# Filler products on the query weights in front of full-array work in the cross attention of head size 8

## The chip, the cores and the metric

One core of one Trainium2 chip. The metric is device time in microseconds (us), the median of several executions; lower is better.

## The reference, cut to what matters

Two transformer blocks run over 64 sequences of 128 tokens, width 160. Each block has self attention, cross attention on 77 context tokens of width 96, and a gated feed-forward. The change acts in the cross attention of the first block: 20 heads of size 8.

```python
def _attn(x, ctx, wq, wk, wv, wo, bo, heads):      # heads = 20
    b, n, _ = x.shape
    j = ctx.shape[1]
    dh = wq.shape[1] // heads                      # 8
    scale = dh ** (-0.5)
    q = (x @ wq).reshape(b, n, heads, dh).transpose(0, 2, 1, 3)
    k = (ctx @ wk).reshape(b, j, heads, dh).transpose(0, 2, 1, 3)
    v = (ctx @ wv).reshape(b, j, heads, dh).transpose(0, 2, 1, 3)
    sim = jnp.einsum('bhid,bhjd->bhij', q, k) * scale
    a = jax.nn.softmax(sim, axis=-1)
    out = jnp.einsum('bhij,bhjd->bhid', a, v)
    out = out.transpose(0, 2, 1, 3).reshape(b, n, heads * dh)
    return out @ wo + bo
...
h2 = _ln(x, n2_g, n2_b)
x = _attn(h2, context, q2, k2, v2, o2_w, o2_b, heads) + x
```

## The kernel before

The stages run one after the other: self attention (tiles named a_), cross attention (c_) and feed-forward (f_) of the first block, then the same of the second. In the cross attention of the first block four sequences make a quad, and 16 quads are worked off in ten steps each (`s` from 0 to 9); a step handles two heads of the four sequences. Every step has on TensorE eight score products on 31 rows of the array, eight transposed score products on 32 rows, and 16 small products of values with probabilities. Beside these, each step has one or two other jobs: projections of the next quad (s 0 to 3), sums of the quad before last (s 1 and 3), transposes of the normalised tokens (s 4 and 6), output products (s 5 and 7), value projections (s 8 and 9). The order on TensorE is fixed by the program; each step's scores wait for VectorE's maxima of the step before, and its transposed scores wait for ScalarE's exponentials of the step before. float32 projections are split into products of fp32r parts, one array pass each.

Of the kernel before, what the change touches and what calls it, by code (L numbers as in the profile page):

```python
# [19 lines left out]
P = 128  # L20
SEQS, TOK, D = 64, 128, 160
# [12 lines left out]
QUADS = SEQS // (2 * PAIR)  # L34
STEPS = SEQS * GROUPS
QUAD = 4
QUNITS = GROUPS * GROUP // 2
# [4 lines left out]
def live(value, total):  # L42

    return not isinstance(value, int) or 0 <= value < total


def due(count):

    return not isinstance(count, int) or count > 0
# [33 lines left out]
class Norm:  # L83
# [87 lines left out]
    def tensor_transpose(self, e, n):  # L171
        nc = self.m.nc
        if due(n + 1):
            e.wait_ge(self.s_h, n + 1)
        if due(n * 2):
            e.wait_ge(self.s_y, n * 2)
        used, count = self.done_reading(n)
        if due(count):
            e.wait_ge(used, count)
        for part in range(2):  # L180
            for a in range(PAIR):
                last = nc.tensor.transpose(self.bank[:, part * PAIR * P + a * P: part * PAIR * P + (a + 1) * P],  # L182
                                           self.h[:, a, part * P:(part + 1) * P], self.m.ident[:])
        last.then_inc(self.s_hT, 1)
# [164 lines left out]
class QuadNorm:  # L349
# [74 lines left out]
        nc.gpsimd.tensor_tensor(m.xquad(seq), m.xquad(seq), self.params.out_bias[:].unsqueeze(1).broadcast_to([P, QUAD, D]),  # L424
                                ALU.add).then_inc(self.s_biased, 1)

    def tensor_transpose(self, e, n, part):
        nc = self.m.nc
        e.wait_ge(self.s_h, n + 1)
        for a in range(QUAD):  # L430
            last = nc.tensor.transpose(self.bank[:, a * P:(a + 1) * P], self.h[:, a, part * P:(part + 1) * P], self.m.ident[:])
        last.then_inc(self.s_hT, 1)
# [33 lines left out]
def attention_small(m, tag, cross, wo, context, params, weights, following):  # L466

    nc = m.nc
# [3 lines left out]
    HALF = D // 2  # L472
    SPREAD = 4
    ST_LAG, PV_LAG = 5, 6

    with ExitStack() as ctx:
        sb = lambda name, shape, dt=F32: ctx.enter_context(nc.sbuf_tensor(f"{tag}_{name}", shape, dt))
        sem = lambda name: m.semaphore(ctx, f"{tag}_{name}")
        bank = lambda name: ctx.enter_context(nc.psum_tensor(f"{tag}_{name}_bank", [P, 512], F32))
        banks2 = lambda name: ctx.enter_context(nc.psum_tensor(f"{tag}_{name}_banks", [P, 2, 512], F32))  # L480
        scores, scoresT, heads_bank = banks2("scores"), banks2("scoresT"), bank("heads")
        even_bank, odd_bank, max_bank = bank("even"), bank("odd"), bank("max")

        wparts = [[sb(f"w{i}_{part}", [P, D], F32R) for part in ("high", "low", "stack")] for i in range(3)]
        w_out = sb("w_out", [HALF, 2, D])
        norm = QuadNorm(m, ctx, tag, even_bank, params, weights)
# [61 lines left out]
        def projection_at(q, k):  # L548

            s, n = k % QUNITS, quad_of(q, k) + 1  # L550
            return (s, n, (k // QUNITS + 1) % 2) if s < 4 and live(n, QUADS) else None
# [216 lines left out]

        @block.tensor
        def _(pe):  # L770
            def scores_step(q, k):

                n, s, par, g, half = unit_of(q, k), k % QUNITS, k // QUNITS % 2, k % QUNITS // 2, k % 2
                if not live(n, UNITS):
                    return
                if due(n):
                    pe.wait_ge(s_negmax, n)
                if s < 2:
                    pe.wait_ge(s_stack[half], 16 * STACK_DMAS * (quad_of(q, k) + 1))
                for a in range(QUAD):  # L780
                    for jj in range(2):
                        rows = slice(32 * (2 * half + jj), 32 * (2 * half + jj) + 31)
                        last = nc.tensor.matmul(scores[:, jj, a * EVEN:(a + 1) * EVEN], q_stack[par][rows, g, a * P:(a + 1) * P],  # L783
                                                k_stack[par][rows, g, a * NK:a * NK + EVEN], start=True, stop=True)
                last.then_inc(s_scores, 1)
# [37 lines left out]
            def project(q, k):  # L823

                tile = projection_at(q, k)
                if not tile:
                    return
                t, n, par = tile
                half = t % 2
                cols = slice(half * HALF, (half + 1) * HALF)  # L830
                if t == 0:
                    pe.wait_ge(norm.s_split, n + 1)
                if t < 2 and due(n):
                    pe.wait_ge(s_v, 2 * n - 1 + t)
                if cross and t == 0:
                    pe.wait_ge(s_ctx_split, n + 1)
                if t >= 2:
                    pe.wait_ge(s_proj_split, 4 * n + t - 1)
                hh, hl, hs = norm.high[par][:], norm.low[par][:], norm.stack[par][0:STACK, :]
                out_bank = (even_bank, odd_bank)[half]  # L840
                wh, wl, ws = wparts[t // 2]
                if t >= 2 and cross:
                    pe.wait_ge(s_ctx_split, n + 1)
                    ch, cl = ctx_high[0:CTX_D, :], ctx_low[0:CTX_D, :]
                    last = products(nc, out_bank[0:HALF, 0:QUAD * NK],
                                    [(wh[0:CTX_D, cols], ch), (wh[0:CTX_D, cols], cl), (wl[0:CTX_D, cols], ch)])
                else:
                    last = products(nc, out_bank[0:HALF, :],
                                    [(wh[:, cols], hh), (wh[:, cols], hl), (wl[:, cols], hh), (ws[0:STACK, cols], hs)])
                last.then_inc(s_proj, 1)  # L850

            def step(q, k):
                s, local, ahead = k % QUNITS, k // QUNITS, quad_of(q, k) + 2
# [4 lines left out]
                if made:  # L858
                    g, par, order, n = made
# [8 lines left out]
                if spread:  # L868
                    half, n = spread
# [4 lines left out]
                    for b in range(2):  # L874
                        for r in range(2):
                            col = (2 * b + r) * P
                            last = nc.tensor.matmul(max_bank[0:HALF, col:col + P], m.select[0:HALF, b, 2 * half + r, :], sums[:],
                                                    start=True, stop=True)
                    last.then_inc(s_spread, 1)
                if s == 4 and live(ahead, QUADS):  # L880
                    if due(ahead):
                        pe.wait_ge(s_proj_split, 4 * (ahead - 1) + 3)
                    norm.tensor_transpose(pe, ahead, 0)
                if s == 6 and live(ahead, QUADS):
                    pe.wait_ge(norm.s_y, 2 * ahead + 1)
                    norm.tensor_transpose(pe, ahead, 1)
                values = values_at(q, k)
                if values:
                    c, n, par = values
                    if c == 0:  # L890
                        pe.wait_ge(norm.s_y, upto(2 * (n + 1) + 2, 2 * QUADS))
                        if isinstance(n, int) and n == QUADS - 1:
                            pe.wait_ge(s_proj_split, 4 * n + 3)
                    elif isinstance(n, int) and n < 3:
                        pe.wait_ge(s_proj_split, 4 * n + 4)
                    else:
                        pe.wait_ge(s_resid, 2 * (n - 3) + 2)
                    vh, vl, vs = wparts[2]
                    for i in range(2):
                        tok = slice((2 * c + i) * NK, (2 * c + i + 1) * NK)  # L900
                        place = (even_bank, odd_bank)[c][0:NK, i * D:(i + 1) * D]
                        if cross:
                            ch, cl = ctx_high[0:CTX_D, tok], ctx_low[0:CTX_D, tok]
                            last = products(nc, place, [(ch, vh[0:CTX_D, :]), (ch, vl[0:CTX_D, :]), (cl, vh[0:CTX_D, :])])
                        else:
                            hh, hl, hs = norm.high[par][:, tok], norm.low[par][:, tok], norm.stack[par][0:STACK, tok]
                            last = products(nc, place, [(hh, vh[:]), (hh, vl[:]), (hl, vh[:]), (hs, vs[0:STACK, :])])
                    last.then_inc(s_vproj, 1)
                result = result_at(q, k)
                if result:  # L910
                    c, n = result
                    if isinstance(n, int) and n == 0 and c == 0:
                        pe.wait_ge(s_wo_in, 16 * GROUP)
                    if c:
                        pe.wait_ge(s_resid, 2 * n + 1)
                    else:
                        pe.wait_ge(s_out, 2 * n + 2)
                        pe.wait_ge(s_proj_split, upto(4 * (n + 3) + 4, 4 * QUADS))
                        if isinstance(n, int) and n + 3 >= QUADS:
                            pe.wait_ge(s_resid, 2 * n)  # L920
                    for i in range(2):
                        tok = slice((2 * i + c) * P, (2 * i + c + 1) * P)
                        for half in range(2):
                            last = nc.tensor.matmul(odd_bank[:, i * D:(i + 1) * D], out[:, half, tok], w_out[:, half, :],
                                                    start=(half == 0), stop=(half == 1))
                    last.then_inc(s_y, 1)
# [10 lines left out]
            def prepare(k):  # L937
                if k == QUNITS - 1:
                    weights.wait_split(pe)

            run(pe, step, prepare)


# [682 lines left out]
```

## Time and profile before

| what | before |
| --- | --- |
| median of 3 runs | 4061.24 us (4060.48 to 4071.21) |
| the profiled execution: time, span | 4059.68 us, 4057.9 us |
| TensorE (PE) busy over the span | 3848.0 us (95%) |
| mean granted TensorE clock over the span | 0.896 |
| self attention, 25 to 486 us: granted clock | 0.91 |
| cross attention, 548 to 1146 us: PE, ScalarE (ACT), VectorE (DVE) busy | 596.28, 312.96, 245.17 us |

The granted clock is a share of full speed (2.4 GHz); its other level is half of it (1.2 GHz), and a value between them is a mean over the stretch. A busy PE is not PE at its peak: the same product is busy for longer at the lower clock.

### The profile page before, as it was taken

The numbers are of one execution on the slowest core, as the hardware profiler recorded it, in microseconds if no ns is written. First come the engines' busy times: TensorE is split into PE (matmuls) and PEld (weight loads), VectorE is DVE, ScalarE is ACT, GpSimd is POOL, SyncE is SP. The second block draws the span as 40 slices with busy tenths as digits, with TensorE's granted clock in tenths as the row PEclk, the third lists the DMA queues.
The fourth block names the chain that finished last, engine by engine and source line by source line (L and its number), as shares of the span: only waits on it lengthen the run. The fifth ranks groups of instructions, "written<-read, shape, count | busy, mean of one in ns | idle before, by whom it ended". The sixth has DMA issues, their size and how long they took to land. (4 is left out here: it accounts for less than half of the span.)

```text
span 4057.9 us, 101732 instructions
## 1 busy us (share of the span) xinstructions
PE 3848.0 (95%) x38592; PEld 3327.7 (82%) x38592; DVE 2323.5 (57%) x4208; ACT 2166.9 (53%) x5452; POOL 1215.0 (30%) x1313
## 2 busy tenths in 40 slices
PE   5999979999979979999999999979999999999899
PEld 3777757777769969888898888868888888888798
DVE  3677534434335546666666666645555555556555
ACT  3677545555434455555555555545555555555444
POOL 3122031111024423333333333322222222222443
PEclk7899855555569989999999999989999999999999
DMA  3333222122110010000000000000000000000000
GB/s 101 91 94 96 62 71 59 47 62 56 50 36 0 0 42 1 0 0 0 0 0 0 0 0 0 1 24 3 2 2 2 2 2 2 2 2 1 16 19 21
DMA packets 97875, 98.56 MB, mean 24 GB/s; under 512 B 27664, under 2 KB 73104, under 8 KB 97680
## 3 DMA queue, kind: packets, MB, share of 16 engines
q1 hardware_dynamic: 94480, 94.50, 8.6%
q8 instruction: 141, 2.31, 0.2%
q10 hardware_dynamic: 3200, 1.31, 0.1%
q14 instruction: 54, 0.44, 0.0%
HBM read 20.76 MB, written 5.24 MB: 6 GB/s over the span
## 5 line engine op out<-in xcount | busy, mean ns | idle before, releaser
L1070 POOL TENSOR_TENSOR a_probs<-a_probs,a_rsums 128x1024 f32<-128x1024 f32 x160 | 303.6, 1898 | 750.4 <-DVE a_rsums L1168 750.4
L1090 ACT ACTIVATE a_probs<-a_scores_banks,a_negmax 128x128 f32<-128x128 f32 x1280 | 366.6, 376 | 297.6 <-DVE a_negmax L1156 297.6
L1070 POOL TENSOR_TENSOR c_probs<-c_probs,c_rsums 128x616 f32<-128x616 f32 x160 | 201.4, 1259 | 768.3 <-DVE c_rsums L1168 768.2
L1090 ACT ACTIVATE c_probs<-c_scores_banks,c_negmax 128x77 f32<-128x77 f32 x1280 | 312.0, 334 | 203.9 <-DVE c_negmax L1156 203.9
L1149 DVE COPY c_outT<-c_out_bank 128x512 f32<-128x512 f32 x160 | 110.7, 692 | 370.7 <-PE c_out_bank L1310 310.5
L1433 ACT ACTIVATE f_gate<-f_up_bank,bias 128x256 f32<-128x256 f32 x320 | 151.0, 472 | 288.2 <-PE f_up_bank L323 288.2
L1457 DVE SCALAR_TENSOR_TENSOR f_hidden<-f_up_bank,bias,f_gate 128x256 f32<-128x256 f32 x320 | 149.6, 481 | 254.8 <-ACT f_gate L1433 136.9
L1149 DVE COPY a_outT<-a_out_bank 128x512 f32<-128x512 f32 x160 | 110.6, 691 | 298.1 <-PE a_out_bank L1310 246.1
L681 ACT ACTIVATE c_probs<-c_scoresT_banks 77x1024 f32<-77x1024 f32 x160 | 163.0, 1019 | 172.2 <-PE c_scoresT_banks L800 171.9
L1156 DVE TENSOR_REDUCE a_negmax<-a_scores_banks 128x4 f32<-128x512 f32 x320 | 206.2, 686 | 73.9 <-PE a_scores_banks L1211 73.9
L738 DVE TENSOR_REDUCE a_negmax<-a_scores_banks 128x8 f32<-128x1024 f32 x160 | 195.6, 1222 | 81.7 <-PE a_scores_banks L783 80.0
L323 PE MATMUL f_up_bank<-f_high,w_high 128*128 128x256 f32 x640 | 214.3, 335 | 22.0 <-DVE f_hidden L1457 15.1
L738 DVE TENSOR_REDUCE c_negmax<-c_scores_banks 128x8 f32<-128x616 f32 x160 | 127.9, 799 | 187.2 <-PE c_scores_banks L783 186.4
L1509 PE MATMUL f_y_bank<-w_out,f_hidden 128*128 128x160 f32 x1280 | 226.5, 299 | 0.2
L1239 PE MATMUL a_y_bank<-w_out,a_outT 128*128 128x160 f32 x1280 | 200.6, 300 | 0.8 <-DVE a_outT L1149 0.8
L1239 PE MATMUL c_y_bank<-w_out,c_outT 128*128 128x160 f32 x1280 | 200.5, 300 | 0.8 <-DVE c_outT L1149 0.8
L681 ACT ACTIVATE a_probs<-a_scoresT_banks 128x1024 f32<-128x1024 f32 x160 | 164.3, 1027 | 58.6 <-PE a_scoresT_banks L800 58.5
L1166 DVE TENSOR_REDUCE a_sums<-a_probs 128x8 f32<-128x1024 f32 x160 | 192.8, 1205 | 0.0
L1173 DVE COPY a_probsT<-a_pt_banks 128x1024 f32<-128x1024 f32 x160 | 189.3, 1183 | 0.3 <-PE a_pt_banks L1224 0.3
L1173 DVE COPY c_probsT<-c_pt_banks 77x1024 f32<-77x1024 f32 x160 | 188.7, 1179 | 0.3 <-PE c_pt_banks L1224 0.3
L783 PEld LDWEIGHTS c_scores_banks<-c_k_stack,c_q_stack 31*128 31x128 f32 x1280 | 143.9, 309 | 53.6 <-issue 47.5
L1310 PEld LDWEIGHTS c_out_bank<-c_probsT,c_v 77*64 77x64 f32 x2560 | 136.5, 136 | 61.9 <-issue 54.9
(340 smaller groups left out, 11853.5 us busy)
## 6 DMA issues: line engine op xcount, KB each, us to landing
a_q_stack<-a_q_compact SPq DMA_DIRECT2D x96, 160.0 KB, 3.4
a_k_stack<-a_k_compact SPq DMA_DIRECT2D x96, 160.0 KB, 3.6
c_q_stack<-c_q_compact SPq DMA_DIRECT2D x96, 160.0 KB, 3.2
c_k_stack<-c_k_compact SPq DMA_DIRECT2D x96, 96.2 KB, 2.8
x_tokens<-in_x SPq DMA_DIRECT2D x16, 320.0 KB, 5.0
a_out<-a_heads SPq DMA_DIRECT2D x64, 80.0 KB, 2.5
c_out<-c_heads SPq DMA_DIRECT2D x64, 80.0 KB, 2.0
out_x<-x_tokens SPq DMA_DIRECT2D x32, 160.0 KB, 1.9
```

The lines of the kernel that those rows point to most:

```text
L323: last = nc.tensor.matmul(out, stationary, moving, start=(i == 0), stop=(i == len(pairs) - 1))
L681: nc.scalar.activation(probs[i][0:NK, :, :], scoresT[0:NK, :, :], ACT.Exp).then_inc(s_exp, 1)
L738: nc.vector.tensor_reduce(out=negmax[order % 2][:, half * 2 * QUAD:(half + 1) * 2 * QUAD].rearrange("p (j a) -> p j a", j=2), in_=scores[: ...
L1070: nc.gpsimd.tensor_tensor(probs[i][:], probs[i][:], rsums[(k - 1) % 2][:].unsqueeze(2).broadcast_to([P, UNIT, NK]), ALU.mult).then_inc(s_p ...
L1090: done = nc.scalar.activation(probs[i][:, h, :], scores[:, h // GROUP, h % GROUP * NK:(h % GROUP + 1) * NK], ACT.Exp, bias=negmax[k % 2][: ...
L1149: nc.vector.tensor_copy(outT[:], out_bank[:]).then_inc(s_outT, 1)
L1156: nc.vector.tensor_reduce(out=negmax[k % 2][:, j * GROUP:(j + 1) * GROUP], in_=scores[:, j, 0:GROUP * NK].rearrange("p (h k) -> p h k", h= ...
L1166: nc.vector.tensor_reduce(out=sums[i][:], in_=probs[(k - 1) % 5][:], axis=AX.X, op=ALU.add).then_inc(s_sums, 1)
L1173: nc.vector.tensor_copy(probsT[0:NK, :, :].rearrange("p (j h) k -> p j (h k)", j=2), pt[0:NK, :, :]).then_inc(s_probsT, 1)
L1239: last = nc.tensor.matmul(y_bank[:, a * D:(a + 1) * D], outT[:, (2 * c + a) * P:(2 * c + a + 1) * P], m.wo[:, 2 * g + c, :], start=(g == 0 ...
L1433: nc.scalar.activation(gate[k % 2][:], up_bank[k % 2][:, PAIR * P:], gelu, bias=bias1[:, TILES + s:TILES + s + 1], scale=1.0).then_inc(s_g ...
L1509: last = nc.tensor.matmul(y_bank[ypar][a][:, 0:D], act_t[k % 2][:, a * P:(a + 1) * P], m.wo[:, t, :], start=(t == 0), stop=(t == TILES - 1))
```

## The change

In seven of the ten steps of a quad, three to six products of the query weights with themselves (128 rows, 128 columns of stationary data, 160 columns moving) are issued in front of the step's other job, behind that job's waits. They write to the PSUM bank that the job then overwrites, with `start=True`, and nothing reads what they wrote. In step 1 of the quads 1, 3, 6, 9 and 12 twelve of them stand in front of the query projection. Only the cross attention has them (`cross`), in quads 0 to 15 and where the step's job exists.

```diff
--- before.py
+++ after.py
@@ -424,9 +424,10 @@
         nc.gpsimd.tensor_tensor(m.xquad(seq), m.xquad(seq), self.params.out_bias[:].unsqueeze(1).broadcast_to([P, QUAD, D]),
                                 ALU.add).then_inc(self.s_biased, 1)
 
-    def tensor_transpose(self, e, n, part):
+    def tensor_transpose(self, e, n, part, keep=lambda bank: None):
         nc = self.m.nc
         e.wait_ge(self.s_h, n + 1)
+        keep(self.bank)
         for a in range(QUAD):
             last = nc.tensor.transpose(self.bank[:, a * P:(a + 1) * P], self.h[:, a, part * P:(part + 1) * P], self.m.ident[:])
         last.then_inc(self.s_hT, 1)
@@ -472,6 +473,8 @@
     HALF = D // 2
     SPREAD = 4
     ST_LAG, PV_LAG = 5, 6
+    KEEP = {2: 3, 4: 3, 5: 4, 6: 3, 7: 4, 8: 6, 9: 4}
+    BURST, BURST_QUADS = 12, (1, 3, 6, 9, 12)
 
     with ExitStack() as ctx:
         sb = lambda name, shape, dt=F32: ctx.enter_context(nc.sbuf_tensor(f"{tag}_{name}", shape, dt))
@@ -768,6 +771,18 @@
 
         @block.tensor
         def _(pe):
+            def keep_busy(k):
+
+
+                s, n = k % QUNITS, k // QUNITS
+                extra = KEEP.get(s, 0) + (BURST if s == 1 and n in BURST_QUADS else 0)
+                count = extra if cross and 0 <= n < QUADS else 0
+
+                def fill(place):
+                    for i in range(count):
+                        nc.tensor.matmul(place[:, 0:D], wparts[0][0][:, 0:P], wparts[0][0][:], start=True, stop=True)
+                return fill
+
             def scores_step(q, k):
 
                 n, s, par, g, half = unit_of(q, k), k % QUNITS, k // QUNITS % 2, k % QUNITS // 2, k % 2
@@ -841,6 +856,8 @@
                 wh, wl, ws = wparts[t // 2]
                 if t >= 2 and cross:
                     pe.wait_ge(s_ctx_split, n + 1)
+                keep_busy(k)(out_bank)
+                if t >= 2 and cross:
                     ch, cl = ctx_high[0:CTX_D, :], ctx_low[0:CTX_D, :]
                     last = products(nc, out_bank[0:HALF, 0:QUAD * NK],
                                     [(wh[0:CTX_D, cols], ch), (wh[0:CTX_D, cols], cl), (wl[0:CTX_D, cols], ch)])
@@ -880,10 +897,10 @@
                 if s == 4 and live(ahead, QUADS):
                     if due(ahead):
                         pe.wait_ge(s_proj_split, 4 * (ahead - 1) + 3)
-                    norm.tensor_transpose(pe, ahead, 0)
+                    norm.tensor_transpose(pe, ahead, 0, keep_busy(k))
                 if s == 6 and live(ahead, QUADS):
                     pe.wait_ge(norm.s_y, 2 * ahead + 1)
-                    norm.tensor_transpose(pe, ahead, 1)
+                    norm.tensor_transpose(pe, ahead, 1, keep_busy(k))
                 values = values_at(q, k)
                 if values:
                     c, n, par = values
@@ -896,6 +913,7 @@
                     else:
                         pe.wait_ge(s_resid, 2 * (n - 3) + 2)
                     vh, vl, vs = wparts[2]
+                    keep_busy(k)((even_bank, odd_bank)[c])
                     for i in range(2):
                         tok = slice((2 * c + i) * NK, (2 * c + i + 1) * NK)
                         place = (even_bank, odd_bank)[c][0:NK, i * D:(i + 1) * D]
@@ -918,6 +936,7 @@
                         pe.wait_ge(s_proj_split, upto(4 * (n + 3) + 4, 4 * QUADS))
                         if isinstance(n, int) and n + 3 >= QUADS:
                             pe.wait_ge(s_resid, 2 * n)
+                    keep_busy(k)(odd_bank)
                     for i in range(2):
                         tok = slice((2 * i + c) * P, (2 * i + c + 1) * P)
                         for half in range(2):
```

## Rows read from the trace of the kernel before

**Rows 1.** Windows: start:end, length; busy us (x instructions) by engine, granted clock, DMA, GB/s.

```profile
548.00:1146.00 598.00, 596.28 (x6206) 451.19 (x6204) 245.17 (x448) 312.96 (x480) 82.91 (x84) 0.52 0.19 54
614.00:626.00 12.00, 11.79 (x194) 9.63 (x195) 7.39 (x12) 8.28 (x14) 4.31 (x4) 0.93 0.18 52
```

**Rows 2.** Timeline of TensorE, value products of step 2 and step 6, two quads.

```profile
616.16 0.64 PE L818 MATMUL c_heads_bank<-c_probs,c_v 77*32 77x128 f32 x16
...
625.51 0.96 PE L818 MATMUL c_heads_bank<-c_probs,c_v 77*32 77x128 f32 x16
...
885.80 1.08 PE L818 MATMUL c_heads_bank<-c_probs,c_v 77*32 77x128 f32 x16
...
901.23 1.08 PE L818 MATMUL c_heads_bank<-c_probs,c_v 77*32 77x128 f32 x16
```

**Rows 3.** Timeline of TensorE, two products of 160 columns one behind the other.

```profile
910.18 0.34 PE L323 MATMUL c_even_bank<-c_w_low,c_ctx_high 96*77 96x160 f32 x1
910.32 0.34 PE L323 MATMUL c_even_bank<-c_w_high,c_ctx_low 96*77 96x160 f32 x1
```

## The prediction

> TensorE bounds the cross attention: busy 596 of 598 us, ScalarE only 313, at a mean granted clock of 0.52 [rows 1]. So nearly the whole stage runs at 1.2 GHz although the engine is never idle; its row-strip score products, which fill a quarter of the array, seem not to earn the full clock. Around 614 us, just behind the two wide query projections, the clock rose to 2.4 GHz and was lost again about 11 us later, in the light steps [rows 1].
>
> What that clock is worth: from step 2 to step 6 the value products are 9.35 us apart at full clock and 15.43 us at half, a ratio of 0.61; it isn't one half, because at full clock ScalarE's exponentials come in between [rows 2]. The whole stage at full clock would take 598 x 0.61 = 362 us, 236 us less.
>
> The change removes nothing. It adds 391 products in the light steps and 60 in the five bursts, all in TensorE's order and so on the path. One of 160 columns takes a slot of 0.14 us at half clock [rows 3], by estimate 0.07 at full: 451 of them cost 60 us at half clock and 30 at full. Held from end to end, the clock gives 236 - 30, about 205 us, and the time is 3855. I expect it to be gained only behind the first burst and lost now and then until the next burst; held for about three quarters of the stage it gives 177, less some 38 for fillers: 139 us, so about 3920. The stages behind it keep their clock and their times.
>
> The strongest way to the other side: three or four fillers a step are too few beside the strip products, the clock stays at half, and the fillers only lengthen a full TensorE, for 4061 + 60 = 4121 us.
>
> I predict 3920 us, with a range of 3850 to 4040, and chances of 0.8 for faster, 0.03 for the same and 0.17 for slower.

## The result and the profile after

The change makes the kernel faster.

| what | before | after |
| --- | --- | --- |
| median | 4066.22 us (4060.48 to 4075.84, 4 runs) | 3931.16 us (3914.55 to 3976.24, 4 runs) |
| ratio, after to before | | 0.9654, 95% interval 0.9628 to 0.9681 |
| span of the profiled execution | 4057.9 us | 3912.8 us |
| mean granted clock over the span | 0.896 | 0.951 |
| products on TensorE | 38592 | 39043 |

A ratio leaves out executions that lie more than 1.5% above the fastest of their kernel; here that is the one of 3976.24 us. The profiled execution of the kernel after is the fastest of its four (3914.55 us).

The page of the kernel after, busy time by engine and the granted clock in 40 slices (a tenth of full speed per digit, 9 is 90% or more; a slice is 97.8 us):

```profile
PE 3701.5 (95%) x39043; PEld 3236.1 (83%) x39043; DVE 2320.6 (59%) x4208; ACT 2153.9 (55%) x5452; POOL 1215.1 (31%) x1313
...
PEclk7999956999699899999999999899999999999999
```

There are 451 products more and 146.5 us less of busy TensorE. The other engines' busy times are nearly those of before: the work didn't shrink, the same products took less time. Where this happened, the windows of the kernel after tell (start:end, length; busy us (x instructions) of PE, PEld, DVE, ACT, POOL; granted clock; DMA share; GB/s). The first answers to the first line of [rows 1]; the stage now ends at 1005 us instead of 1146.

```profile
548.00:1005.00 457.00, 452.93 (x6648) 361.33 (x6648) 238.49 (x435) 299.80 (x477) 79.82 (x81) 0.85 0.25 71
...
580.00:590.00 10.00, 8.95 (x181) 6.78 (x180) 5.96 (x9) 8.30 (x14) 2.09 (x2) 1.00 0.25 72
592.00:656.00 64.00, 64.00 (x626) 50.69 (x622) 23.81 (x47) 30.66 (x47) 8.07 (x9) 0.50 0.18 53
660.00:964.00 304.00, 302.86 (x5091) 244.06 (x5081) 186.45 (x341) 226.88 (x367) 59.28 (x60) 1.00 0.30 85
968.00:1005.00 37.00, 36.02 (x369) 27.30 (x362) 8.22 (x12) 15.21 (x21) 0.00 (x0) 0.50 0.04 13
```

The clock came up at 580 us behind the burst of quad 1 and fell again at 590. It came up behind the burst of quad 3 and then stayed for more than 300 us, to the last quads, which have no next quad to project. Outside the 10 us at 580 TensorE is busy at nearly 100% at both levels; only the granted clock, and how many instructions fit into a microsecond (16.7 of them against 9.8), tell the two long windows apart.

The pace of a quad is read from one job that comes once in each, the transposes of the context tokens in step 9. Timeline of TensorE, kernel before (start us, us, engine line op, tiles, shapes, count):

```profile
874.47 0.71 PE L934 MATMUL c_even_bank<-ident,c_ctx_in 77*96 77x77 f32 x4
...
913.88 0.71 PE L934 MATMUL c_even_bank<-ident,c_ctx_in 77*96 77x77 f32 x4
```

The same of the kernel after, two quads at half clock and two at full:

```profile
601.97 0.71 PE L953 MATMUL c_even_bank<-ident,c_ctx_in 77*96 77x77 f32 x4
...
646.82 0.71 PE L953 MATMUL c_even_bank<-ident,c_ctx_in 77*96 77x77 f32 x4
...
755.24 0.43 PE L953 MATMUL c_even_bank<-ident,c_ctx_in 77*96 77x77 f32 x4
...
780.39 0.43 PE L953 MATMUL c_even_bank<-ident,c_ctx_in 77*96 77x77 f32 x4
```

A quad took 39.41 us at half clock before. With its 27 light fillers it takes 44.85 us at half clock and 25.15 us at full. So a quad at full clock gains 14.3 us, and one at half clock loses 5.4: the change pays only where the clock is up. From the first of these transposes to the last, the kernel before took 536.9 us (527.76 to 1064.71) and the kernel after 414.5 (519.42 to 933.93): 122.4 of the 145.1 us. Another 14.3 lie behind the last one, where the quads that run out still had the clock for 30 us. The other 8.3 lie ahead of the first one, where the change adds nothing; in the run with one burst, below, the first one came at 527.55 again, so those are no gain of the change, which is then 136.7 us.

What the fillers cost, timeline of TensorE of the kernel after, the burst at half clock (quad 1), three light fillers at half clock, the burst at full clock, and light fillers of steps 4 and 5 at full clock:

```profile
575.74 2.85 PE L783 MATMUL c_odd_bank<-c_w_high 128*128 128x160 f32 x12
578.39 0.63 PE L323 MATMUL c_odd_bank<-c_high,c_w_high 128*80 128x512 f32 x1
...
614.35 0.91 PE L783 MATMUL c_even_bank<-c_w_high 128*128 128x160 f32 x3
615.05 0.46 PE L323 MATMUL c_even_bank<-c_ctx_high,c_w_high 96*80 96x308 f32 x1
...
732.77 1.57 PE L783 MATMUL c_odd_bank<-c_w_high 128*128 128x160 f32 x12
734.18 0.40 PE L323 MATMUL c_odd_bank<-c_high,c_w_high 128*80 128x512 f32 x1
...
741.92 0.55 PE L783 MATMUL c_even_bank<-c_w_high 128*128 128x160 f32 x3
742.30 0.61 PE L432 MATMUL c_even_bank<-ident,c_h 128*128 128x128 f32 x4
...
743.98 0.68 PE L783 MATMUL c_odd_bank<-c_w_high 128*128 128x160 f32 x4
744.50 1.29 PE L943 MATMUL c_odd_bank<-c_w_out,c_out 80*128 80x160 f32 x8
```

From the start of the fillers to the start of the job behind them: 2.65 us for twelve and 0.70 for three at half clock, 0.22 and 0.23 us each; 1.41 for twelve, 0.38 for three and 0.52 for four at full clock, 0.12 to 0.13 each. The products of [rows 3], with 77 stationary columns instead of 128, took 0.14 at half clock. This is what a filler takes of TensorE's time; what it adds to the kernel's time is less at full clock, as worked out below.

### The profile page after: what moved, and what is told of

It is laid out like the page before. It is cut to its first block and busy times, and to the rows that moved or that the text cites. A ratio compares the mean times of both kernels' runs of the same rounds, so it can differ in the third digit from the quotient of the medians.

```text
span 3912.8 us, 102634 instructions
## 1 busy us (share of the span) xinstructions
PE 3701.5 (95%) x39043; PEld 3236.1 (83%) x39043; DVE 2320.6 (59%) x4208; ACT 2153.9 (55%) x5452; POOL 1215.1 (31%) x1313
## 5 line engine op out<-in xcount | busy, mean ns | idle before, releaser
L1329 PEld LDWEIGHTS a_out_bank<-a_probsT,a_v 128*64 128x64 f32 x2560 | 136.5, 136 | 61.2 <-issue 45.1
```

Source lines behind the costliest of these rows:

```text
L1329: last = nc.tensor.matmul(out_bank[dh * j:dh * j + dh, i * P:(i + 1) * P], v[2 * par + a][0:NK, 4 * g + 2 * c + j, :], probsT[0:NK, j * GR ...
```

## The experiments

The theory: the gain is TensorE's clock alone. A burst in front of the query projection raises it, the light fillers hold it, and both do so by filling the array. The rivals: one of the two parts does both jobs; the kernel's own work would hold the clock once it is up; it is the number of products, not how much of the array they fill. Four kernels ran beside the kernel before (4067.87 us, 4059.63 to 4078.55, 7 runs). Each differs from the changed kernel in one place.

### Light fillers without the bursts

```diff
-    BURST, BURST_QUADS = 12, (1, 3, 6, 9, 12)
+    BURST, BURST_QUADS = 12, ()
```

> The fillers of the light steps stay, the bursts of twelve are left out. Theory (a burst raises the clock, the fillers of the light steps only hold it): a quad at half clock costs 44.9 us instead of 39.4, and the clock rises late, by chance, or not at all: between 4000 us (raised where the kernel before had it by itself at one quad) and 4066 + 14 x 5.4 = 4142 us (never raised). Rival (the light fillers alone raise it and hold it): the clock is at full speed from quad 3 or 4 on, and the time is the one of the changed kernel less at most 7 us, about 3925 us.

Measured: four executions at 3942.29, 4145.51, 3943.22 and 4142.49 us. The longer pair is what the theory gave for a clock that never rises, the shorter pair comes near the rival; that one kernel does both was on neither side. The profiled execution is the one of 3942.29 us; its windows (columns as above):

```profile
548.00:704.00 156.00, 155.10 (x1518) 120.85 (x1518) 58.36 (x111) 76.56 (x119) 23.31 (x25) 0.50 0.19 53
708.00:964.00 256.00, 255.49 (x4312) 205.38 (x4305) 160.85 (x298) 194.88 (x317) 55.23 (x56) 1.00 0.30 84
```

The clock rose by itself at 707 us, behind the two query projections of quad 4, and was held to the tail. Its quads took 44.85 us up to there and 25.13 us from there on. The two longer executions have no trace, but their mean granted clock was recorded, 0.887 and 0.888 against 0.940 in the two shorter ones, and their times are the ones for a clock that never rises: 14 full quads at 5.4 us more give 4143 us. So the light fillers hold the clock, and without a burst it rose in two of four executions.

### The bursts without the light fillers

```diff
-    KEEP = {2: 3, 4: 3, 5: 4, 6: 3, 7: 4, 8: 6, 9: 4}
+    KEEP = {}
```

> The five bursts stay, the fillers of the light steps are left out. Theory (the light fillers are what holds the clock): the clock rises behind each burst and falls in the light steps of the same quad, some 10 us later; each such stretch gives back some 6 us and each burst costs 1.4 to 2.7 us, so 4040 to 4066 us, with a granted clock near 0.6 over the stage. Rival (once raised, the clock stays up by the kernel's own work, as in the self attention): about 3915 us, since no light fillers have to be paid for.

Measured: 4070.92, 4000.67, 4060.85 and 4042.89 us. The median of all four, 4051.87, is 0.4% below the kernel before; the ratio of 0.9892 (0.9826 to 0.9958) is that of the two shortest alone. Windows of the profiled execution (4070.92 us): the whole stage, three of the stretches at full clock, and one between them:

```profile
548.00:1164.00 616.00, 608.44 (x6320) 464.55 (x6321) 248.22 (x453) 312.74 (x481) 82.85 (x84) 0.53 0.19 53
...
656.00:666.00 10.00, 9.82 (x174) 7.73 (x172) 6.70 (x11) 7.12 (x12) 0.42 (x1) 0.99 0.17 50
770.00:778.00 8.00, 8.00 (x151) 6.47 (x146) 5.50 (x9) 5.76 (x11) 0.49 (x1) 1.00 0.07 20
1004.00:1014.00 10.00, 9.88 (x169) 7.90 (x167) 6.32 (x11) 6.74 (x12) 1.00 (x1) 0.98 0.14 40
668.00:700.00 32.00, 32.00 (x324) 24.08 (x322) 13.43 (x26) 16.15 (x25) 5.92 (x6) 0.50 0.15 43
```

The clock rose behind four of the five bursts and was gone some 10 us later each time, with TensorE busy for 32.00 of the 32 us at half clock after the stretch of quad 3. Three of the quads with such a stretch took 34.9 to 35.3 us instead of 39.4. The fifth burst, in quad 9, raised nothing and cost its 2.6 us (a quad of 41.96 us). The kernel before, too, has two such stretches, which nothing was added for: behind the query projections at 615 us, and again at 963 us. So in the traced execution the clock didn't stay up by the kernel's own work, and the rival is out there. The execution of 4000.67 us, well under what was expected, has no trace, but its mean granted clock was 0.917 against 0.896 in the traced one. As the clock has two levels, the time at half clock is by estimate 2 x (1 - mean clock) x span: 664 us against 846. So it had some 180 us less at half clock, nearly five quads, and was 70 us shorter. There the kernel's own work may have held the clock for some quads; which ones is not known.

### The same fillers on a quarter of the array's rows

```diff
-                        nc.tensor.matmul(place[:, 0:D], wparts[0][0][:, 0:P], wparts[0][0][:], start=True, stop=True)
+                        nc.tensor.matmul(place[:, 0:D], wparts[0][0][0:32, 0:P], wparts[0][0][0:32, :], start=True, stop=True)
```

> All 451 fillers stay where they are, with the same 128 columns of weights and 160 moving columns, but on 32 of the 128 rows of the array. Theory (what counts for the clock is how much of the array the products fill, which is why the strip products with a never idle TensorE run at half clock): the clock stays at half, the fillers are paid for at 0.20 to 0.22 us each: 4066 + 14 x 5.4 + 5 x 2.7 = about 4155 us. Rival (more products of any height do it): about 3930 us, as the changed kernel.

Measured: 4194.57 us median (4191.12 to 4195.74), ratio 1.0316, interval 1.0293 to 1.0338. Windows of the whole stage and of its longest even stretch:

```profile
548.00:1290.00 742.00, 738.68 (x6674) 564.10 (x6673) 243.27 (x439) 313.74 (x479) 82.24 (x83) 0.50 0.16 44
...
824.00:1290.00 466.00, 463.58 (x4184) 354.83 (x4183) 149.40 (x263) 192.58 (x291) 41.40 (x42) 0.50 0.15 43
```

All 451 fillers are there, TensorE is as busy as ever, and the clock stays at half but for some 3.5 us each at 769 and at 817 us. The 12 us up to the end of the first of these:

```profile
761.00:773.00 12.00, 12.00 (x130) 8.23 (x134) 5.67 (x16) 5.55 (x10) 5.93 (x6) 0.64 0.05 12
```

The clock fell there, at 773 us, with TensorE busy all the time.

With the number and the columns of the products unchanged, 96 rows less turn 135 us of gain into 127 us of loss. The loss is 40 us above what was expected, and the timeline of TensorE shows why:

```profile
912.11 0.38 PE L882 MATMUL c_max_bank<-ident,c_negmax 128*16 128x128 f32 x1
912.42 0.93 PE L783 MATMUL c_even_bank<-c_w_high 32*128 32x160 f32 x3
913.28 0.55 PE L323 MATMUL c_even_bank<-c_ctx_high,c_w_high 96*80 96x308 f32 x1
```

Three fillers on 32 rows begin 0.31 us behind the transpose ahead of them and take 0.86 us to the next job; those on 128 rows began 0.04 us behind it and took 0.70. A quad costs 47.49 us, 8.1 more than before, or 0.30 us for each light filler instead of 0.20. So this run changes two things, the rows and the time of a filler, and doesn't take them apart. What it does rule out is a lack of work: TensorE had next to no idle time to fill.

### One burst instead of five

```diff
-    BURST, BURST_QUADS = 12, (1, 3, 6, 9, 12)
+    BURST, BURST_QUADS = 12, (3,)
```

> Everything as in the changed kernel, but only one burst, that of quad 3. Theory (a burst is needed once, then the light fillers hold the clock until the last two quads): clock at full speed from quad 3 to the tail, three bursts at 1.4 us less, but without the short gain in quad 1: 3905 to 3930 us. Rival (the clock falls again between bursts and the later ones bring it back): each quad at half clock costs 19.7 us more, so 3990 us or more if it falls by the middle of the stage.

Measured: 3914.83 us median (3906.18 to 3923.78), ratio 0.9631, interval 0.9603 to 0.9659. Windows, up to the burst of quad 3 and from there to the tail:

```profile
548.00:668.00 120.00, 119.00 (x1131) 91.48 (x1130) 46.46 (x93) 57.17 (x90) 21.25 (x23) 0.50 0.19 52
672.00:984.00 312.00, 310.48 (x5270) 249.43 (x5269) 191.83 (x349) 233.96 (x377) 59.28 (x60) 1.00 0.29 83
```

The light fillers hold the clock for 312 us behind a single burst, as the theory has it, with 25.14 us for each quad. Its ratio and that of the change (0.9654, 0.9628 to 0.9681) overlap: the four other bursts bring nothing that can be measured. The clock came up in all four executions of each of the two kernels (mean 0.933 to 0.951), against two of four without any burst; that a burst makes the difference rests on these few. At full clock each costs 1.35 us (a quad of 26.5 against 25.14 us).

## Why the prediction was right

The main cause is TensorE's clock. The change adds 451 products that nobody reads: three to six "light fillers" in most steps of the cross attention of head size 8, and bursts of twelve in five of its 16 quads (groups of four sequences). In this stage the kernel before had TensorE busy for 596 of 598 us at a mean granted clock of 0.52; with the fillers the stage has a mean of 0.85, and one stretch of 304 us without a break at 1.00, which is 2.4 GHz. A quad takes 25.15 us in that stretch and took 39.41 us at 1.2 GHz. The kernel took 3931 us (ratio 0.9654, 0.9628 to 0.9681), where 3920 with a range of 3850 to 4040 was forecast. Going through the steps:

- **Products on strips of the array don't earn the clock, even with TensorE never idle.** Right, as far as the runs reach. Before, the clock stood at 0.50 for 274 us in a row with TensorE busy for all of the 274. With the same 451 fillers on 32 rows of the array instead of 128 the clock stayed at 0.50 (466 us in a row, TensorE busy for 463.6), and the kernel took 4194.6 us, 3.2% more than before. Those fillers were also longer, 0.30 us instead of 0.20, so the rows alone are not shown to be the cause. The Trainium skill ("TensorE: Matmul & The Clock Gate", section "What's actually happening") says that a hardware block sets the clock "based on how busy the PE has been recently"; read as busy time in a profile this doesn't hold here, where an engine busy for 100% of the time stayed at half clock.
- **The burst raises the clock, the light fillers hold it.** Right for the light fillers. Without them the clock rose behind four of five bursts and fell some 10 us later each time, and the four executions had a median of 4051.9 us. For the burst it rests on few executions: with the light fillers and one burst or five the clock came up in eight of eight, with the light fillers alone in two of four (3942 and 3943 us, the other two 4142 and 4145), and without the light fillers one burst of the five raised nothing.
- **Held for about three quarters of the stage, lost now and then until the next burst.** The share was about right, the picture wasn't. In the profiled execution the clock was lost once, in quad 1, and behind the burst of quad 3 it wasn't lost again until the tail: 10 us and some 308 us at full clock out of 457, 70%. With the burst of quad 3 alone the kernel took 3914.8 us; the others bring nothing measurable. The other three executions had mean clocks of 0.945, 0.945 and 0.933 over the span, against 0.951. By estimate, as 2 x (1 - mean clock) x span, that is 49, 48 and 149 us more at half clock, or one quad and three; a quad with fillers takes 19.7 us more at half clock, so they should be some 20 and 65 us longer, and they were 16, 17 and 62.
- **The price of a filler, and that all of it is on the path.** This is the step that missed. All 451 fillers were taken to lie on the path, for 60 us at half clock (451 x 0.14 is 63) and 30 at full. A filler was put at 0.14 us at half clock, from products with 77 stationary columns, and by estimate at half of that at full clock. It has 128 stationary columns, and it took 0.22 us of TensorE's time at half clock and 0.12 to 0.13 at full. The kernel before had a nearer row, in its feed-forward: four products of the same shape at full clock (start us, us, engine line op, tiles, shapes, count), 0.44 us from their start to that of the next job, 0.11 each.

```profile
1202.07 0.71 PE L1509 MATMUL f_y_bank<-w_out,f_hidden 128*128 128x160 f32 x4
1202.51 0.39 PE L323 MATMUL f_up_bank<-f_high,w_high 128*128 128x256 f32 x1
```

At half clock 27 fillers made a quad 5.44 us longer, 0.20 each: nearly all of it was on the path. At full clock it wasn't. From the value products of step 2 to those of step 6 the kernel before took 9.35 us at full clock; with ten fillers in between, the kernel after took 9.65:

```profile
736.65 0.64 PE L833 MATMUL c_heads_bank<-c_probs,c_v 77*32 77x128 f32 x16
...
746.30 0.64 PE L833 MATMUL c_heads_bank<-c_probs,c_v 77*32 77x128 f32 x16
```

So ten fillers, 1.28 us of TensorE's time, added 0.30 us, 0.03 each. Steps 2 and 4, with three fillers each, took 0.29 and 0.30 us longer than before; step 5, with four, took 2.89 us against 3.19, 0.30 less. In step 5 the wait had changed sides. TensorE and then ScalarE in step 5 at full clock, kernel before, then kernel after (start us, us, engine line op, tiles, shapes, [idle before <- releaser]):

```profile
624.99 0.49 PE L800 MATMUL c_scoresT_banks<-c_q_stack,c_k_stack 32*77 32x128 f32 x8 [0.18 <-ACT c_probs L681]
...
623.40 0.62 ACT L449 CAST c_high<-c_y 128x512 fp32r<-128x512 f32 x1
623.93 1.01 ACT L681 ACTIVATE c_probs<-c_scoresT_banks 77x1024 f32<-77x1024 f32 x1
...
625.52 1.02 ACT L681 ACTIVATE c_probs<-c_scoresT_banks 77x1024 f32<-77x1024 f32 x1
```

```profile
744.18 0.62 ACT L450 CAST c_high<-c_y 128x512 fp32r<-128x512 f32 x1
744.71 1.01 ACT L684 ACTIVATE c_probs<-c_scoresT_banks 77x1024 f32<-77x1024 f32 x1
...
746.49 1.02 ACT L684 ACTIVATE c_probs<-c_scoresT_banks 77x1024 f32<-77x1024 f32 x1 [0.29 <-PE c_scoresT_banks L815]
```

Before, ScalarE's exponentials followed with no idle time in front of them, and TensorE waited for them. With the fillers it is ScalarE that waits, 0.29 us, for TensorE.

In all, by estimate, 66 light fillers at half clock (0.20 each), two bursts there (2.65) and three at full clock (1.35) cost 22.6 us. The 325 light ones at full clock come on top, at 0.03 each, or with the whole 0.125 for the 205 that stand in steps 6 to 9: some 32 to 52 us, where 38 were forecast. That the sum is near is luck: the price at half clock was too low, and at full clock the overlap with the wait for ScalarE was left out.

- **The worth of the clock.** Right as far as rows reach. The forecast took the ratio of 0.61 (9.35 us at full clock, 15.43 at half, step 2 to step 6) for the whole stage: 236 us, and 177 for three quarters of it. The kernel before had a second stretch at full clock, from 963 us, with 9.34 us for the same steps, and two stretches of the kernel without the light fillers had 9.34 and 9.36. The 136.7 us gained, with 32 to 52 us of fillers, make 169 to 189. The steps from step 6 to step 2 of the next quad have no row at full clock without fillers, so more isn't known. The reason given for a ratio above one half, ScalarE's exponentials in between, holds for the last of the four steps. Its value products, kernel before, at full and at half clock:

```profile
622.32 0.64 PE L818 MATMUL c_heads_bank<-c_probs,c_v 77*32 77x128 f32 x16
...
896.78 1.08 PE L818 MATMUL c_heads_bank<-c_probs,c_v 77*32 77x128 f32 x16
```

From these value products to the next ones (at 625.51 and 901.23) it is 3.19 us at full and 4.45 at half clock, 0.72. The three steps ahead of it took 6.16 and 10.98 us, 0.56 without any wait.

- **The stages behind are unchanged.** Right: 2855 us of the kernel before (from 1202 us) and 2856 us of the one after (from 1056 us) have the same clock of 0.99, with TensorE busy for 2749.84 and 2750.20 us.

One rival stays to be answered: that the light fillers hold the clock by taking away TensorE's idle moments. The Trainium skill ("TensorE: Matmul & The Clock Gate", section "HAM oscillation — how this bites in real kernels") names idle gaps of TensorE as what loses the clock. Small ones did stand ahead of most falls: 0.18 us in the kernel before (above), and 0.62 us, 1 us ahead of the fall in quad 1 of the kernel after:

```profile
588.87 0.49 PE L815 MATMUL c_scoresT_banks<-c_q_stack,c_k_stack 32*77 32x128 f32 x8 [0.62 <-ACT c_probs L684]
```

That is step 5, which has fillers only where it has an output product, from quad 2 on; no run tried fillers there in quad 1. But with the fillers on 32 rows the clock fell at 773 us with TensorE busy for 12.00 of the 12 us before. So idle moments may lose it, and their absence doesn't hold it; here the measurement decides.

What stays open: why the clock is up for less of the time in some executions than in others (3976 us for the changed kernel, with a mean clock of 0.933), what held it for longer in the execution of 4001 us without the light fillers (0.917), and what makes it rise by chance in one execution without bursts and not in the next.

## What to carry to other kernels

Read the granted clock stage by stage before anything else: this stage, with TensorE at 100% busy and a clock of 0.50, had 39.4 - 25.1 = 14 us in 39 to gain, and the busy share alone hid it. Where the work is made of narrow strips, products over the whole array that nobody reads can be worth it, but they have to be judged as a pair: something dense that raises the clock once, and a little in every light step that holds it. Price them at both levels: here one cost 0.20 us at half clock and as little as 0.03 at full, where another engine was part of the limit. Without the burst two of four executions were nearly 2% slower than with no fillers at all, so time such a kernel several times and look at each time by itself.

## What the runs showed of the hardware that was not expected

- The same kernel has two outcomes, 200 us apart, with nothing between them in four executions: 3942, 3943, 4142 and 4145 us with the light fillers alone.
- A product on 32 rows with 128 stationary columns was dearer than the same one on 128 rows: at half clock three took 0.86 us to the next job instead of 0.70, and began 0.31 instead of 0.04 us behind the transpose ahead of them. The weight loads of three were busy for 0.71 and 0.72 us. The equal times agree with the Trainium skill ("TensorE: Matmul & The Clock Gate", section "LDWEIGHTS (loading the stationary operand)"), where the load's time goes by its columns and not by its rows; what makes the narrow product start later is not shown.
